# First pair of an audio kernel: one pass over three tiles, or tile by tile on separate PSUM banks

### What is the reference?

```python
h = two_rounds_of_low_pass(x, h0)                 # (16, 192, 256)
qkv = relu(layernorm(h) @ qkv_weight.T)           # 32 heads of 8
q, k, v = split(qkv)
vk = einsum('bnhe,bnhd->bhed', concat(v, 1), k)   # per sequence and head
vk_q = einsum('bhed,bnhd->bnhe', vk, q)
h = h + (vk_q[..., :8] / (vk_q[..., 8:] + 1e-15)).reshape(B, N, C) @ proj_weight.T + proj_bias
z = layernorm(h)
best = argmax(z @ gate_w.T)                       # one expert for each token
return h + z + z @ expert_w[best].T
```

### Which lines change?

In step -1 the filter's 20 products are put in order of tile, each tile into a bank of its own (0, 1, 2), and ScalarE copies a tile out as soon as it is done. Each tile is transposed into a bank of its own (5, 6, 7), and split on its own. The first tile's transposes stand between the filter products of tiles 1 and 2; the gate products stand between the transposes of tiles 1 and 2 and write bank 0. The two groups of `warm_up` products are gone. VectorE makes the statistics after all three splits, and the reciprocal deviation and the copy of the gate's result at the start of step 0. Keys and values of a tile wait for that tile's low part. The identity is loaded by a transfer of its own between the two halves of pair 0's input, and the other constants are waited for later.

```diff
+        first_conv, first_flips = (b0, b1, b2), (b5, b6, b7)
-            load(0, 0)
-            sp.dma_start(consts[:, :], const_c).then_inc(S["const_loaded"], 16)
+            load(0, 0, lambda: sp.dma_start(ident, const_c[:, 0:P]).then_inc(S["ident_loaded"], 16))
+            sp.dma_start(consts[:, P:], const_c[:, P:]).then_inc(S["const_loaded"], 16)
...
 ScalarE, step -1
-                    act.wait_ge(S["centred"], KC)
+                    first_h(0)
                     for k in range(KC):
+                        act.wait_ge(S["centred"], k + 1)
                         nc.scalar.activation(wqkg_hi[:, k, :], wqkg[k][:, :], ACT.Copy).then_inc(S["wqkg_hi_ready"], 1)
+                    first_hi(0)
+                    first_h(1)
+                    first_h(2)
+                    first_hi(1)
+                    first_hi(2)
...
 VectorE, step -1 and step 0
-                    dve.wait_ge(S["wprojb_loaded"], 16)
-                    nc.vector.tensor_copy(bias_cols[:, :, :], wprojb_sb[:, :, C:].to_broadcast([P, KC, P])).then_inc(S["bias_cols_ready"], 1)
                     for k in range(KC):
+                        if k == 1:
+                            dve.wait_ge(S["wprojb_loaded"], 16)
+                            nc.vector.tensor_copy(bias_cols[:, :, :], wprojb_sb[:, :, C:].to_broadcast([P, KC, P])).then_inc(S["bias_cols_ready"], 1)
                         dve.wait_ge(S["wqkg_hi_ready"], k + 1)
                         nc.vector.tensor_tensor(wqkg_lo[:, k, :], wqkg[k][:, :], wqkg_hi[:, k, :].bitcast(F32), ALU.subtract).then_inc(S["wqkg_split"], 1)
+                    for t in range(TT):
...
+                        nc.vector.tensor_tensor(xT_lo[0][:, :, t * P:(t + 1) * P], first_flips[t][:, 0:C].rearrange("p (k t) -> p k t", k=KC),
+                                                xT_hi[0][:, :, t * P:(t + 1) * P].bitcast(F32), ALU.subtract).then_inc(S["xT_lo_part" if t < TT - 1 else "xT_lo_ready"], 1)
                 if isinstance(s, int) and s == 0:
+                    first_rstd(s, a)
+                    dve.wait_ge(S["gate_done"], 1)
+                    nc.vector.tensor_copy(gate_out[:, :], b0[:, 0:(KC + 1) * E]).then_inc(S["gate_out_ready"], 1)
                     token_scores(s, a)
...
 TensorE
+                if first:
+                    for t, order in enumerate(([(0, 0), (1, 0), (2, 0), (3, 0), (1, 1), (2, 1), (3, 1)],
+                                               [(4, 0), (5, 0), (6, 0), (7, 0), (4, 1), (7, 1)],
+                                               [(8, 0), (9, 0), (10, 0), (11, 0), (8, 1), (9, 1), (10, 1)])):
+                        if t == 1:
+                            pe.wait_ge(x_rest_loaded[a], 16 * load)
+                        for q, further in order:
+                            ins = rows(q, bool(further))
+                        ins.then_inc(S["conv_done" if t == TT - 1 else "conv_part"], 1)
+                        if t == 1:
+                            first_flip(0)
+                    return
...
                     weight_mean()
-                    conv(0, 1, conv_tiles)
-                    warm_up(4, b2)
-                    pe.wait_ge(S["const_loaded"], 16)
-                    token_flip(0, 0)
-                    gate_products()
-                    warm_up(6, b2)
-                    pe.wait_ge(S["rank_consts"], 1)
+                    conv(0, 1, [bank[:, 0:C] for bank in first_conv], first=True)
+                    first_flip(1)
+                    gate_products(b0)
+                    first_flip(2)
                 if now and isinstance(s, int) and s == 0:
                     pe.wait_ge(S["wqkg_split"], KC)
-                    pe.wait_ge(S["xT_lo_ready"], s + 1)
-                    keys_values(s, a, 0, b3, b4)
+                    for t, (keys, values) in enumerate(kv_banks):
+                        if t < TT - 1:
+                            pe.wait_ge(S["xT_lo_part"], t + 1)
+                        else:
+                            pe.wait_ge(S["xT_lo_ready"], 1)
+                        keys_values(s, a, t, keys, values)
                     pe.wait_ge(S["gate_out_ready"], 1)
-                    keys_values(s, a, 1, b5, b2)
-                    keys_values(s, a, 2, b6, b7)
...
                     pe.wait_ge(S["kv_ready"], TT * s + TT)
+                    if isinstance(s, int) and s == 0:
+                        pe.wait_ge(S["const_loaded"], 16)
+                        pe.wait_ge(S["rank_consts"], 1)
```

More of the change, by code:

```diff
@@ L188, in audio_tower @@
         y_stored = [sem(f"y_stored{i}") for i in range(RING)]
-        names = """taps_loaded const_loaded bias_loaded wqkg_loaded wprojb_loaded wproj_loaded wexp_loaded margin_stored zero_ready id_start
+        names = """taps_loaded ident_loaded const_loaded bias_loaded wqkg_loaded wprojb_loaded wproj_loaded wexp_loaded margin_stored zero_ready id_start
             eps_ready kv_ones warm_rows_zero mean_w_ready filt_ps filt_ready wqkg_mean centred wqkg_hi_ready wqkg_split bias_cols_ready gate_done gate_out_ready
             wproj_hi_ready wproj_split wexp_plus wexp_hi_ready wexp_split rank_consts
-            conv_done h_ready hb_ready stats1_done var1_ready std1_ready rstd1_ready
+            conv_part h_part t1_part xT_hi_part xT_lo_part conv_done h_ready hb_ready stats1_done var1_ready std1_ready rstd1_ready
             t1_done xT_hi_ready xT_lo_ready kv_done kv_ready score_h_ready q_done q0_ready q1_ready vk_done bd_ready
@@ L256, in _, with load @@
             sp.dma_start(second[:, :, :], windows(taps[1, :], 2 * GRP, 1).rearrange("m (o k) -> m o k", k=2)).then_inc(S["taps_loaded"], 16)
-            def load(s, a):
+            def load(s, a, between=None):
                 xs = xp[s]
@@ L261, in load @@
                 for b in range(2):
+                    if b and between:
+                        between()
                     sp.dma_start(xb[a][:, NJ * b + 1:NJ * (b + 1), :],
@@ L389, in step @@
                 if isinstance(s, int) and s in (0, 1):
+                    pool.wait_ge(S["ident_loaded"], 16)
                     pool.wait_ge(S["wexp_loaded"], 16 * (s + 1))
@@ L456, in step, with first_h, first_hi @@
                 if isinstance(s, int) and s == -1:
-                    act.wait_ge(S["centred"], KC)
+                    def first_h(t):
+                        if t < TT - 1:
+                            act.wait_ge(S["conv_part"], t + 1)
+                        else:
+                            act.wait_ge(S["conv_done"], 1)
+                        nc.scalar.activation(h[0][:, t * C:(t + 1) * C], first_conv[t][:, 0:C], ACT.Copy).then_inc(S["h_part" if t < TT - 1 else "h_ready"], 1)
+                    def first_hi(t):
+                        if t < TT - 1:
+                            act.wait_ge(S["t1_part"], t + 1)
+                        else:
+                            act.wait_ge(S["t1_done"], 1)
+                        nc.scalar.activation(xT_hi[0][:, :, t * P:(t + 1) * P], first_flips[t][:, 0:C].rearrange("p (k t) -> p k t", k=KC),
+                                             ACT.Copy).then_inc(S["xT_hi_part" if t < TT - 1 else "xT_hi_ready"], 1)
+                    first_h(0)
                     for k in range(KC):
+                        act.wait_ge(S["centred"], k + 1)
                         nc.scalar.activation(wqkg_hi[:, k, :], wqkg[k][:, :], ACT.Copy).then_inc(S["wqkg_hi_ready"], 1)
+                    first_hi(0)
[3 more added lines that the diff above has]
+                    first_hi(2)
                 if isinstance(s, int) and s == 0:
@@ L462, in step @@
                     keys_values_all(s, a)
-                if nxt:
+                if nxt and not (isinstance(s, int) and s == -1):
                     act.wait_ge(S["conv_done"], s + 2)
@@ L711, in step @@
                         nc.vector.tensor_tensor(wqkg[k][:, :], wqkg[k][:, :], mean_ps[:, 0:WIDE], ALU.subtract).then_inc(S["centred"], 1)
-                    dve.wait_ge(S["wprojb_loaded"], 16)
-                    nc.vector.tensor_copy(bias_cols[:, :, :], wprojb_sb[:, :, C:].to_broadcast([P, KC, P])).then_inc(S["bias_cols_ready"], 1)
                     for k in range(KC):
+                        if k == 1:
+                            dve.wait_ge(S["wprojb_loaded"], 16)
+                            nc.vector.tensor_copy(bias_cols[:, :, :], wprojb_sb[:, :, C:].to_broadcast([P, KC, P])).then_inc(S["bias_cols_ready"], 1)
                         dve.wait_ge(S["wqkg_hi_ready"], k + 1)
                         nc.vector.tensor_tensor(wqkg_lo[:, k, :], wqkg[k][:, :], wqkg_hi[:, k, :].bitcast(F32), ALU.subtract).then_inc(S["wqkg_split"], 1)
+                    for t in range(TT):
+                        if t < TT - 1:
+                            dve.wait_ge(S["xT_hi_part"], t + 1)
+                        else:
+                            dve.wait_ge(S["xT_hi_ready"], 1)
```

(27 more changed lines are left out.)

### What did one profiled run look like?

The page is one execution under the profiler, slowest core; times in us unless marked ns, Lnnn a source line. Parts: engine busy times, 40 slices in busy tenths (PEclk is TensorE's granted clock), DMA queues, the critical chain, the costliest instruction groups (busy, mean ns, idle before and its releaser), DMA issues.

```text
span 200.2 us, 5449 instructions
## 1 busy us (share of the span) xinstructions
PE 170.1 (85%) x1917; PEld 145.4 (73%) x1919; DVE 126.7 (63%) x460; ACT 86.2 (43%) x177; POOL 90.0 (45%) x132
## 2 busy tenths in 40 slices
PE   7997989999999899999999998993749799899200
PEld 4456777987997787997997997982738579898100
DVE  0174069569649939839839739599478987787300
ACT  2042547821861802722723722702235559795000
POOL 8214081008146527137136136150425677777770
PEclk9999999999999999999999999996586999999955
DMA  5999995049912902811001001011712567773210
GB/s 152 343 380 397 210 380 181 5 142 367 325 36 71 300 15 70 271 67 60 0 26 54 0 26 56 0 55 44 220 56 69 172 194 231 216 201 119 80 48 0
DMA packets 22411, 28.24 MB, mean 141 GB/s; under 512 B 2223, under 2 KB 20343, under 8 KB 22136
## 3 DMA queue, kind: packets, MB, share of 16 engines
q1 hardware_dynamic: 19752, 21.65, 35.1%
q0 software_dynamic: 2640, 6.34, 8.5%
HBM read 20.59 MB, written 8.31 MB: 144 GB/s over the span
## 4 chain that ended last, share of the span: by engine, by line
PE 56%; DVE 18%; issue 8%; DMA 5%; POOL 4%; ACT 3%; SPq 2%; POOLq 1%; DVEq 0%
PE ps L873 36%; PE ps L849 7%; POOL out_dram L400 4%; DMA wprojb_sb<-in_wprojb_dram 4%; DVE stats L533 3%; PE ps L1046 3%; PE ps L929 2%; PE ps L911 2%; PE ps L1076 2%; PE ps L1016 2%; DVE att L568 2%; DMA xb<-sorted_rows 1%; ACT xT_hi L493 1%; DVE rden L565 1%; DVE xb L815 1%
## 5 line engine op out<-in xcount | busy, mean ns | idle before, releaser
L372 POOL DMA_INDIRECT sorted_rows<-row,pos x24 | 24.2, 1007 | 42.0 <-DVE pos L623 31.6
L400 POOL DMA_INDIRECT out_dram<-xb,token x31 | 30.2, 975 | 9.9 <-issue 7.0
L873 PE MATMUL ps<-wqkg_hi,xT_hi 128*128 128x264 f32 (+1 forms) x96 | 28.5, 297 | 1.4 <-DVE xT_lo L767 1.4
L386 POOL TENSOR_TENSOR hb<-h,bias_bc 128x256 f32<-128x256 f32 x24 | 17.0, 745 | 25.5 <-DVE row L588 14.2
L873 PE MATMUL ps<-wqkg_hi,xT_lo 128*128 128x264 f32 (+1 forms) x96 | 27.1, 282 | 0.0
L873 PE MATMUL ps<-wqkg_lo,xT_hi 128*128 128x264 f32 (+1 forms) x96 | 27.1, 282 | 0.0
L873 PE MATMUL ps<-wexp_hi,xT_hi 128*128 x62 | 20.8, 335 | 2.2 <-DVE xb L815 1.8
L873 PEld LDWEIGHTS ps<-wqkg_hi,xT_hi 128*128 128x128 f32 x96 | 18.1, 188 | 4.5 <-issue 4.5
L849 PE MATMUL ps<-xb,filt 128*32 128x256 f32 x320 | 19.5, 382 | 0.4 <-DMA xb<-in_x_dram 0.2
L517 ACT ACTIVATE sxn<-xb 128x256 f32<-128x256 f32 x31 | 18.3, 593 | 3.2 <-DMA xb<-sorted_rows 2.9
L873 PEld LDWEIGHTS ps<-wqkg_lo,xT_hi 128*128 128x128 f32 x96 | 18.1, 188 | 0.0
(11 more groups left out here) (156 smaller groups left out, 427.6 us busy)
## 6 DMA issues: line engine op xcount, KB each, us to landing
xb<-in_x_dram SPq DMA_DIRECT2D x16, 640.0 KB, 6.9
xb<-sorted_rows SPq DMA_DIRECT2D x31, 129.5 KB, 2.8
xb<-in_x_dram SPq DMA_DIRECT2D x8, 256.0 KB, 4.6
wexp<-in_wexpT_dram SPq DMA_DIRECT2D x2, 1024.0 KB, 7.1
sorted_rows<-zero_row SPq DMA_DIRECT2D x1, 1036.0 KB, 13.9
wqkg<-in_wqkgT_dram SPq DMA_DIRECT2D x2, 388.0 KB, 3.9
out_dram<-xb,token POOLq DMA_INDIRECT x31, 2.7
sorted_rows<-row,pos POOLq DMA_INDIRECT x24
```

The source lines that it names most:

```text
L372: pool.indirect_dma_start(sorted_rows, bass.IndirectOffsetOnAxis(ap=pos[a][:, t:t + 1], axis=0), row[a][:, t, :], None, bounds_check=E * R ...
L386: ins = nc.gpsimd.tensor_tensor(hb[n][:, t * C:(t + 1) * C], h[n][:, t * C:(t + 1) * C], bias_bc[:, :], ALU.add)
L400: pool.indirect_dma_start(out_rows, bass.IndirectOffsetOnAxis(ap=token[u][:, 0:1], axis=0), y[u], None, bounds_check=NTOK - 1, oob_is_err= ...
L873: ins = nc.tensor.matmul(o, lhsT[l](k), rhs[r](k), start=i == 0, stop=i == len(terms) - 1)
```

### What were the times without the change?

| what | value |
|---|---|
| median of 3 runs | 202.16 us (201.82 to 202.34) |
| the profiled execution's own time | 202.05 us |
| its span in the profile | 200.2 us |
| mean granted TensorE clock, share of full | 0.943 |
| TensorE matmul busy | 170.1 us (85%) |
| VectorE busy | 126.7 us (63%) |
| ScalarE busy | 86.2 us (43%) |
| GpSimd busy | 90.0 us (45%) |
| data moved | 28.24 MB, 141 GB/s |

### What was predicted before the run?

Behind the opening chain TensorE was taken as the limit. Keys and values 2.9 us earlier, less 0.4 us for the statistics, left 2.5 us: 202.16 - 2.5 = 199.7 us, 198.4 to 201.5 in 8 of 10 cases.

### What happened to the run time?

The kernel now needs 1.1% less time.

The changed kernel takes 199.92 us (median of 5 runs, 199.64 to 200.69), the kernel before beside it 202.07 us (5 runs). The ratio is 0.9889, with a 95% interval of 0.9864 to 0.9914: faster by 2.15 us, about 1.1%. In a later set of runs it took 200.35 us against 201.99 us, ratio 0.9913 (0.9879 to 0.9947). The profiled execution took 200.69 us, the slowest of its five, so its span of 198.6 us shows less of the gain (1.6 us) than the median does.

A forecast was written before the change was run, and what follows sets the result against it.

The forecast's parts named there:

- the 0.4 us taken off for the statistics: Statistics last on VectorE, deviation waiting beside GpSimd: scales near 19.9 us, later work some tenths late; 0.4 us lost.
- 2.9: End of the opening: keys and values of pair 0 start near 15.3 us instead of 18.20, 2.9 us earlier.
- the 2.5 forecast: Whole kernel: the gain of 2.5 us that remains after 0.4 us is taken off, from 202.16 to 199.7 us.
- The opening is a chain, and behind it TensorE is the limit: Opening, to keys and values of pair 0 at 18.20 us: TensorE is full behind it, so time won should reach the end.
- The second half of the input comes at 11.5 us: Start of the chain: pair 0's second input half, 11.26 us before, comes at 11.5 with the identity ahead of it.
- The filter ends near 12.9 us: Pair 0's filter: seven twentieths of 1.49 us hidden ahead, some 1.0 us left with first transposes, end near 12.9 us.
- Copies end at 13.5, TensorE is free at 15.2, keys and values start at 15.3 us: Opening behind the filter: ScalarE copies of 0.35 us each, then transposes and gate products, then keys and values near 15.3 us.
- The way to a slower kernel: Gaps near 10 and 13 us halve TensorE's clock; keys and values cost 4.5 us more, 204.2 us; slower 0.08.

The follow-up runs named there:

- the second run with the later store: The changed kernel with the store of the zero rows (1.06 MB) issued behind pair 2's load, run once more; 199.63 us, ratio 0.9868.

### Why was the prediction right, and where its sum was not?

The main cause of the gain is that TensorE starts pair 0's keys and values 2.54 us earlier (15.66 us instead of 18.20), as the splits are made tile by tile and no longer behind the statistics. 1.68 us of it are left at pair 1's keys and values, and 1.6 at the end of the profile; the median run gains 2.15 us. The forecast was 199.7 us, and the measured time 199.92 us. That the two are so close is partly luck: keys and values started 0.36 us later than forecast, the 0.4 us taken off for the statistics was not lost, and 0.86 us that the forecast did not have was lost behind it, most of it on pair 2's input. In the profile, 2.9 less 0.36 less 0.86 makes 1.68 us, against the 2.5 forecast.

- *The opening is a chain, and behind it TensorE is the limit, so time won reaches the end.* Right from 34 us on; ahead of that 0.86 us of it was lost, see below. In the 15 us from 31 us TensorE is busy for all 15.00 in both kernels, and the lead of 1.68 us at 34 us is 1.66 at 123 us and 1.60 at the last store.
- *The second half of the input comes at 11.5 us.* 11.59.
- *The filter ends near 12.9 us, as some 1.0 us of its products are left.* This step failed: it ended at 14.02. The forecast took some 1.0 us for what was left, a share of the 1.49 us that 20 products take in one run. In groups with transposes between them, the second (12 products) and the third (14) took 1.07 and 1.06 us, 2.13 together. The second group's products alone end at 12.66 us, the first tile's transposes at 13.03.
- *Copies end at 13.5, TensorE is free at 15.2, keys and values start at 15.3 us.* The last copy ended at 14.46 us, but each took 0.38 us where 0.35 was estimated, and the last tile's transposes stood behind the gate products (0.96 and 0.59 us) on TensorE. So only 0.36 us of the filter's 1.1 reached the end of the chain: 15.66 us.
- *0.4 us is lost on the statistics.* This step failed as well. The operation on the deviation did wait beside GpSimd, 0.65 us where it took 0.17 before the change, and the scales came at 19.28 us, not 19.9. ScalarE still ended its last keys and values at 21.97 us, ahead of the end of pair 1's filter at 22.51, and that filter had kept 2.53 us. The Trainium skill, "SBUF — State Buffer", section "SBUF: two separate sides", says that a pair of ports is shared by GpSimd and VectorE operations of certain forms, and that whichever starts first holds it for the whole instruction while the other blocks. The trace agrees in its times: GpSimd's three operations run from 17.74 to 19.87 us, 0.72 to 0.74 each, and the VectorE operation, started at 18.55, ends about 19.2, near the end of the second one. Of which form that operation is, the trace does not show.
- *What was lost in its place* was not in the forecast: the input of pair 2 lands at 30.16 us, and the earlier filter, waiting for it, takes 3.09 us instead of 2.37. Holding back the load behind it changed nothing (landed by 29.96 us, the filter 3.07 us long). With a store of 1.06 MB moved from ahead of it to behind it, the input landed near 24.8 and 26.9 us in two profiles, ahead of any need, and the filter did not wait (it also started later there, at 29.2 to 29.4 us, after a late opening); the time was 0.72 us lower (199.63 against 200.35 us in the same set, intervals of the ratios overlapping). In the kernel before, the same move brought the landing from 30.1 to 25.3 us and left the filter of pair 2 at 31.02 us: that kernel came to its filter too late to meet the limit. The Trainium skill, "DMA: Bandwidth & Descriptors", section "Two DMAs through the same engine are not ordered", says that within one queue of one transfer engine "descriptors *start* in order but are pipelined". Both moves agree: what was issued behind the input did not change its landing, and the store ahead of it did.
- *The way to a slower kernel: without the zero products the clock falls.* It did not fall: TensorE waited 0.68 and 0.79 us near 9 and 11 us and not near 13, and it was busy for 3.20 of the 3.20 us from 15.00, at a granted clock of 1.00. The mechanism is real, though. With the statistics put ahead of the splits again, and the store moved, TensorE idled 1.30 us in that place, the clock fell to 0.50, and keys and values took 6.09 us, 1.55 more than the 4.54 of before (the forecast said 4.5 more). That kernel took 202.10 us, no better than before.

Which part carries the 2.54 us? In the kernel before, ScalarE rounded the transposes only behind the square root of the variance, at 16.27 us, though they were done by 14.6:

```profile
13.75 0.85 PE L929 MATMUL ps<-consts,h 128*128 128x128 f32 x6
16.07 0.30 ACT L482 ACTIVATE std<-mv,eps_t 128x3 f32<-128x3 f32 x1 [2.46 <-DVE mv L539]
16.27 0.79 ACT L493 ACTIVATE xT_hi<-ps 128x768 fp32r<-128x768 f32 x1
18.20 0.36 PE L873 MATMUL ps<-wqkg_hi,xT_hi 128*128 128x264 f32 x1 [1.05 <-DVE xT_lo L767]
```

With only that order turned round (and the six zero products in the way gone) keys and values start 1.73 us earlier. With everything but that order (the work by tiles, the banks, the loads) they start 1.28 us earlier. The two overlap, as both shorten the same wait. Neither alone made a kernel that is measurably faster (ratios 0.9982 and 1.0003, each with an interval that holds 1). Each left TensorE a wait ahead of keys and values, 0.74 and 1.30 us. A fall of the clock there is shown in one profile only, that with the store moved; in the runs of the other two without a profile it is a guess. The runs with the order alone fit it: five took 200.14 to 201.31 us, among them the profiled one, whose clock stayed at 1.00 there, and five took 202.04 to 202.48.

### What carries over to other kernels?

When an engine works in program order, look for work that nobody needs soon standing ahead of work that the next stage waits for: here statistics whose result is applied a stage later. Once an opening is shorter, check the loads that were safely early before; an input that lands at 30 us is a limit that only the faster kernel meets, and what stands ahead of it in the queue can set its landing. Where filler products go and no work takes their place, look at the clock: here it fell behind a gap of 1.30 us in one profile.

### What did the runs show of the hardware?

The first products run at half rate for a time that differs from profile to profile, and the granted clock in the profile's rows says 1.00 all the same. That 1.00 is not a record: the trace's first record of the clock, at 1.00, begins at 6.00 us in the changed kernel and at 10.37 and 10.00 us in its two profiles with the store moved. In the changed kernel the mean of the weights takes 2.77 us; in those two, 4.69 and 4.38, in the same code at the same place. The weight loads of TensorE (PEld) show the spacing, first in the changed kernel, then in the second run with the later store:

```profile
7.14 0.19 PEld L1003 LDWEIGHTS ps<-wqkg,mean_w 128*128 128x128 f32 x1 [0.24 <-issue]
7.57 0.19 PEld L1003 LDWEIGHTS ps<-wqkg,mean_w 128*128 128x128 f32 x1 [0.24 <-issue]
```
```profile
7.64 0.34 PEld L1003 LDWEIGHTS ps<-wqkg,mean_w 128*128 128x128 f32 x1 [0.52 <-issue]
8.49 0.34 PEld L1003 LDWEIGHTS ps<-wqkg,mean_w 128*128 128x128 f32 x1 [0.52 <-issue]
```

0.43 us against 0.85 from one product to the next, as at the two levels of the clock, 2.4 and 1.2 GHz. TensorE had been at work since 1.31 us in both. The move of the store comes after this point in the program, and the kernel before with the same move took 2.85 us, so the move is not shown to be the cause; as the slow start stands in both profiles of the changed kernel with the store moved, chance is not shown either.

In one profile the clock fell behind a gap of 1.30 us (1.00 to 0.50); in another kernel with the same gap, 1.30 us at 15.6 to 16.9 us, it stayed at 1.00. So the length of the gap alone does not decide it.
